# Splitting seven scan buffers as four drives and three states, in place of three and four

**Trace summary.** One profiled execution on the slowest core, in us unless ns is written; L12 is line 12 of the kernel. 1 busy time (PEld: TensorE's weight loads), 2 busy tenths in 40 slices (PEclk: granted clock), 3 DMA queues, 4 the chain that ended last, 5 costly groups with the idle time before them and its releaser, 6 DMA issues.

```text
span 2886.9 us, 38421 instructions
## 1 busy us (share of the span) xinstructions
PE 2693.2 (93%) x13060; PEld 2058.8 (71%) x13060; DVE 2332.0 (81%) x2579; ACT 1531.5 (53%) x2392; POOL 1867.2 (65%) x1048
## 2 busy tenths in 40 slices
PE   6798999899989778899999999999999999999978
PEld 5677777777777645676776776767767767767756
DVE  6888888888888448888888888888888988888882
ACT  3112211221122257678677677687686786776851
POOL 3333333333333149888888888887888888888880
PEclk8899999999999889999999999999999999999989
DMA  4000000000000011021020210210210210201100
GB/s 130 8 15 30 15 15 15 29 15 15 15 29 8 30 74 66 1 82 49 34 75 15 74 67 15 82 67 15 81 67 16 81 66 16 82 29 53 67 8 15
DMA packets 58240, 120.12 MB, mean 42 GB/s; under 512 B 8018, under 2 KB 35668, under 8 KB 58068
## 3 DMA queue, kind: packets, MB, share of 16 engines
q1 hardware_dynamic: 57268, 116.85, 11.3%
q10 hardware_dynamic: 800, 1.08, 0.1%
HBM read 100.62 MB, written 17.30 MB: 41 GB/s over the span
## 4 chain that ended last, share of the span: by engine, by line
PE 57%; issue 22%; DVE 9%; POOL 8%; ACT 3%; DMA 0%; DVEq 0%; POOLq 0%; ACTq 0%; SPq 0%
PE py L789 12%; PE pm L926 8%; PE pm L905 6%; PE pm L954 6%; DVE state L1687 5%; PE pm L1051 4%; POOL prod L1412 4%; PE pm L1021 4%; PE pm L991 4%; PE pm L1073 3%; PE pm L961 2%; POOL x_res L1421 1%; POOL drive L1453 1%; PE pc L679 1%; PE pf L750 1%
## 5 line engine op out<-in xcount | busy, mean ns | idle before, releaser
L1453 POOL TENSOR_TENSOR drive<-b_all,du 128x1024 f32<-128x1024 f32 x512 | 1233.6, 2429 | 150.2 <-DVE state L1687 148.0
L1687 DVE TENSOR_TENSOR_SCAN state<-pd,drive 128x1024 f32<-128x1024 f32 x512 | 1154.6, 2279 | 207.9 <-ACT pd L1248 138.8
L1248 ACT ACTIVATE pd<-delta,a_neg 128x511 f32<-128x511 f32 x1024 | 661.6, 684 | 139.4 <-DVE state L1687 137.1
L789 PEld LDWEIGHTS py<-ident,state 128*128 128x128 f32 x4096 | 475.0, 143 | 155.6 <-issue 79.7
L789 PE MATMUL py<-ident,state 128*128 128x128 f32 x4096 | 528.2, 278 | 51.8 <-DVE state L1687 41.9
L1412 POOL TENSOR_TENSOR prod<-prod 128x512 f32<-128x512 f32 x128 | 236.1, 1869 | 458.9 <-DVE prod L1606 458.9
L1207 ACT COPY quarters_in<-pc 128x512 f32<-128x512 f32 x64 | 37.5, 586 | 411.3 <-PE pc L658 411.3
L954 PE MATMUL pm<-xh,w_dt 128*128 128x512 f32 x512 | 231.6, 596 | 1.8 <-ACT xh L1277 1.8
L926 PE MATMUL pm<-m_hidden,tap_diag 128*128 128x512 f32 x512 | 227.6, 592 | 0.0
L1216 ACT ACTIVATE gated<-pf 128x512 f32<-128x512 f32 x96 | 57.5, 599 | 225.0 <-PE pf L707 164.0
L1606 DVE TENSOR_TENSOR prod<-quarters_in,spec 128x1024 f32<-128x1024 f32 x128 | 176.6, 1421 | 0.0
(11 more groups left out here) (165 smaller groups left out, 4820.4 us busy)
## 6 DMA issues: line engine op xcount, KB each, us to landing
b_all<-b_mid SPq DMA_DIRECT2D x128, 512.0 KB, 7.3
x_in<-in_L_attn_a_x SPq DMA_DIRECT2D x16, 512.0 KB, 4.0
x_mid<-x_res SPq DMA_DIRECT2D x16, 512.0 KB, 2.8
m_norm<-x_mid SPq DMA_DIRECT2D x16, 512.0 KB, 3.9
x_back<-x_mid SPq DMA_DIRECT2D x16, 512.0 KB, 3.8
out_x<-x_back SPq DMA_DIRECT2D x16, 512.0 KB, 2.9
tap_diag<-in_L_attn_a_filter_time ACTq DMA_DIRECT2D x1, 1024.0 KB, 6.6
hidden<-in_L_attn_b_W_in SPq DMA_DIRECT2D x1, 1024.0 KB, 4.9
```

Of the source, the lines that this page charges most:

```text
L789: mm = nc.tensor.matmul(ps_y[:, t * P:(t + 1) * P], state[u % STATES][:, j, t * P:(t + 1) * P], ident[:], start=(g == 0 and j == 0 and t = ...
L1248: e = nc.scalar.activation(decay[u % 2][:, j, 1:], delta[:, k, 1:], ACT.Exp, scale=a_neg[:, k, n:n + 1])
L1453: nc.gpsimd.tensor_tensor(drive[u % DRIVES][:], b_all[:, g * GN:(g + 1) * GN, :], du[:, k, :].unsqueeze(1).to_broadcast([P, GN, L]), ALU.m ...
L1687: nc.vector.tensor_tensor_scan(state[u % STATES][:].rearrange("p g n -> p (g n)"), decay[u % 2][:].rearrange("p g n -> p (g n)"), drive[u ...
```

**Timings so far.**

| what | value |
|---|---|
| time, median of 3 runs | 2888.37 us (2887.46 to 2888.58) |
| time of the profiled execution | 2888.66 us |
| its span | 2886.9 us |
| TensorE matmul busy | 2693.2 us, 93% |
| VectorE busy | 2332.0 us, 81% |
| GpSimd busy | 1867.2 us, 65% |
| ScalarE busy | 1531.5 us, 53% |
| scans, VectorE | 512, mean 2279 ns |
| drives, GpSimd | 512, mean 2429 ns |
| sums of states, TensorE | 4096 matmuls, mean 278 ns |

**Reference program.**

```python
x = x + attn_a(layernorm(x), ...)     # Hyena-like convolutions, B = 16, L = 512, D = 256
x = x + ffn(layernorm(x), ...)
x = x + attn_b(layernorm(x), ...)     # the scan, d_inner = 512, d_state = 16
x = x + ffn(layernorm(x), ...)

# within attn_b
delta = softplus(xh @ W_dt + b_dt)
def step(h, inp):
    d_t, b_t, u_t = inp
    dA  = exp(d_t[:, :, None] * A)
    dBu = d_t[:, :, None] * b_t[:, None, :] * u_t[:, :, None]
    h   = dA * h + dBu
    return (h, h.sum(-1))
y = ys + xh * D
y = y * silu(z)
return y @ W_out + b_out
```

**Change tried.**

```diff
 UNITS = NG * KI
-DRIVES = 3
-STATES = 4
+DRIVES = 4
+STATES = 3
 WORK = 3
```

**Outcome.** The kernel now needs 2.6% more time.

| | median | range |
|---|---|---|
| before | 2888.47 us (4 runs) | 2887.46 to 2888.67 |
| after | 2964.26 us (4 runs) | 2962.63 to 2964.76 |

The change makes the kernel slower: the ratio is 1.0262, with a 95% interval of 1.0244 to 1.028, or 76 us. The span of the profiled execution is 2963.0 us.

A forecast was written before the change was run, and what follows sets the result against it. The prediction took TensorE to bound the second stage, busy 1705 of 1768 us. Waits at the batches' ends, +5 us, and earlier drives, -2 us, gave 2891 us, range 2880 to 2908.

The forecast's parts named there:

- That TensorE sets the time: Second stage: TensorE's matmuls are busy for 1705 of 1768 us, and 82.95 of 83 us in a batch's long stretch.
- all that can be won or lost lies in the 63 us of the second stage in which TensorE wasn't busy: Second stage: no work is added or removed, so gain or loss is limited to TensorE's 63 us or so not busy.
- That VectorE's longer waits cost nothing, as TensorE still has two or more finished states to sum: Second stage, except batch ends: VectorE's waits grow from 20.3 us to 60 to 100 us, most of it costing nothing.
- The batch's end, where the ring of three reaches two units back: Batch's end, where VectorE bounds: a scan is held by about 1 us in some batches, 0 to 15 us at 15 ends.
- The fourth drive, a gain of 0 to 5 us: Second stage: GpSimd runs one unit further ahead; scans waited only 7.1 us for drives, so 0 to 5 us gained.
- The prediction's strongest way to the other side: VectorE's bound stretch: earlier drives bring GpSimd's step-size corrections sooner, shortening it by 0.6 us a batch, to about 2879 us.

**Why the prediction was wrong.**

The forecast was 2891 us, no change within 0.2% the likeliest, with a range of 2880 to 2908 us; the kernel took 2964.26 us.

**That TensorE sets the time: right.** It was busy for 99.2% of the 1000 us from 1600 us on before. From that the prediction took that all that can be won or lost lies in the 63 us of the second stage in which TensorE wasn't busy. That bounds what can be won, not what can be lost: each gap that a change opens in a full engine adds to the time. Idle time rose from 8.5 to 43.4 us in those 1000.

**That VectorE's longer waits cost nothing, as TensorE still has two or more finished states to sum: wrong, and this is the step that failed.** The waits were undersized (60 to 100 us forecast, 159.3 measured), but that isn't the point. TensorE doesn't need states alone. Its order has the gate projection behind the sum of unit 17, and that has to wait until VectorE has made a tile, the low part of the turned rows, behind scan 19, two units further on. With three buffers scan 19 can't start before the sum of unit 16; then come the scan, 2.29 us, and the tile's first half, while TensorE has one sum to do, and it stands for 2.27 us in nearly every batch (15 waits, 32.9 us in all). With four buffers scan 19 needs the sum of unit 15, and there was time enough.

**The main cause of the measured outcome** is this wait of the scans for a sum one unit later, where TensorE needs what VectorE makes two units ahead. Three runs show it. The kernel before, with its buffers unchanged and only the scans' waits set to those of a ring of three, took 2949.6 us against 2887.4, the same as with three drives and three states (2948.95): 62 of the 76 us. Tightening just one of the 32 waits of a batch in the kernel before, that of scan 19, took 2937.4 us against 2887.75; by estimate about 18 of these 50 us go with a lower clock behind the gap, which came less often in the changed kernel. And in the changed kernel, moving the tile for the gate projection from behind scan 19 to behind scan 18 brought 2964.3 down to 2928.4 us. The second such place, the up projection at unit 27 (1.08 us a batch, 16 us in 15 batches), was read from the trace: mending it together with the others removed it there, but the wait moved to unit 28, so what it is worth alone stays open.

**The batch's end, where the ring of three reaches two units back: right in its mechanism, and its size within what was allowed.** 0 to 15 us were allowed for it, 5 the likeliest. In the changed kernel scan 1, which reaches two back, waited for a sum in 9 of the 16 batches, 1.52 us each time. With three drives and three states TensorE took 0.36 us a batch more than before from the sum of unit 3 to that of unit 5, about 5 us in 15 batches by estimate. In the changed kernel, turning the ring so that the short reach falls on the scans 5 and 6 gave back 11 us (2953.2 us), with one of four runs at 2964.3. The delay by the fourth drive, next, falls on the same unit 3, which took 1.25 us with three drives, 2.15 with four, and 1.39 with four and the ring turned: the 11 us here and the 14 us there overlap and can't be added.

**The fourth drive, a gain of 0 to 5 us: wrong in sign.** With three states, three drives took 2949 us and four 2964. GpSimd did get ahead: its wait for scans fell from 148.0 us in the kernel before to 68.7. But TensorE bound, and there was nothing to win; the drives hold up VectorE's step sizes (`delta`, L1711) for longer. With three drives as with four, 48 of the 64 step sizes began while a drive was running, but that drive had 1.1 us to go on average with three and 1.7 with four. Where a step size follows scan 1 it took 1.30 us on average over 12 batches with three drives and 2.21 with four, the step from that scan to the next rose from 3.42 to 4.33 us (3.96 in the kernel before), and the time from TensorE's sum of unit 3 to that of unit 4 from 1.25 to 2.15. That the fourth drive costs the 14 us is shown by the runs; that it does so by way of the step sizes is read from the traces, and no run held a drive back. The prediction's strongest way to the other side, that earlier drives shorten this stretch, went the opposite way.

What is left open: against the kernel before, the changed one loses 3.07 us at the units 17 and 18, 1.08 at unit 27 and 1.26 at the units 3 and 4, which make 5.41 us a batch (unit 20 gives 0.15 back); how the last two add up when mended one at a time isn't known, since a mend can move the wait. With the tile for the gate projection moved, the ring turned and the first hidden product moved together, the kernel took 2935.4 us, 7 us more than with the tile moved alone.

**What to carry to other kernels.**

A ring's size is also how far one engine may run ahead of another, and a schedule tuned with it may need that lead for other tiles than the ring's own. Before a buffer is taken away, look in the consumer's order for each part that needs something the producer makes behind a later unit; with a ring of three, what is made two units ahead can be begun only when the consumer has one sum left before it needs it, and with four when it has two. The total of the producer's waits doesn't tell: with all scans held as by a ring of three, 157 us of them cost 62 us, and with scan 19 alone held, 62 us of them cost 50 us; what tells is whether the engine that bounds has a line of waiting that it didn't have.

**What the runs showed of the hardware.**

A gap in TensorE can cost more than itself. In the changed kernel these windows (length; busy us of PE, PEld, DVE, ACT, POOL; granted clock; DMA share and GB/s) show a gap in one batch, the matmuls behind it, and those behind the same gap in the next batch:

```profile
1810.20:1812.40 2.20, 0.00 (x0) 0.00 (x0) 2.20 (x3) 2.19 (x2) 1.67 (x2) 1.00 0.00 0
1814.00:1817.00 3.00, 3.00 (x13) 2.71 (x12) 1.08 (x1) 2.97 (x4) 2.01 (x2) 0.50 0.02 5
1931.00:1934.00 3.00, 3.00 (x19) 2.56 (x18) 2.25 (x2) 2.98 (x3) 2.02 (x2) 1.00 0.00 0
```

The granted clock was 0.50 behind the first gap, the lower of its two levels (1.2 GHz), and 1.00 behind the second, 2.4 GHz; the eight matmuls of the sum of unit 18 took 1.91 us in the first and 1.03 in the second, each behind a gap of 2.27 us. From the sum of unit 17 to that of unit 19 the first batch took 12.10 us and the second 10.48, so the lower clock cost 1.6 us there. By the traces' clock records it came behind the gap of unit 17 in 4 batches of the changed kernel and in 11 of the kernel with only scan 19 held, and in none of the kernel before, which had no such gap. What decides in which batches it comes, these runs don't show. By estimate 11 times 1.6 us are 18 of the 50 us that the kernel with scan 19 held lost, and 15 gaps of 2.27 us are 34.

VectorE's step sizes depend on what GpSimd does. All instructions of that line, in the kernel after (duration in ns: smallest, median, largest):

```profile
L1711 DVE SCALAR_TENSOR_TENSOR delta<-delta,expo x64: 659/2327/2630, 1045.2 to 2824.2; 128x512 f32<-128x512 f32 x64
```

and with three drives and three states:

```profile
L1711 DVE SCALAR_TENSOR_TENSOR delta<-delta,expo x64: 680/1117/2441, 1041.4 to 2807.9; 128x512 f32<-128x512 f32 x64
```

The work is the same. Where no drive ran beside it, it took 0.68 us (that at 1965.79 us of the kernel after is one). Where a drive was running it ended 0.55 us behind that drive's end, whether the drive had 0.2 or 2.1 us to go, in 47 of 48 cases of the kernel after and in all 62 of the kernel before. In the one other case, at 1149.28 us, the two began within 0.03 us: the step size took 0.66 us and the drive 2.90, where the median drive takes 2.37. The Trainium skill, "SBUF — State Buffer", section "Who interferes with whom", says that a VectorE instruction with two inputs in SBUF contends with a GpSimd instruction that reads SBUF, that the lock on their shared ports is exclusive, and that issue order decides who blocks. This case's traces agree that one of the two waits for the other, with the 0.55 us behind the drive's end and, in the one case, the drive that took 0.5 us longer; which of those two was issued first can't be told from 0.03 us.
